# A compressed interaction network in fp32 on eight cores: one more chunk of layer 3 split, with its low part made by an accumulating transfer

## The edit

In tiles 0 to 6, chunk 2 of group (2,2) is split as well. ScalarE writes the negated rounding of its product to a buffer of its own, ZB. TensorE multiplies ZB by the negated rounded weights NH and by the weights' negated rest NL. A transfer issued by GpSimd, behind its low part of (2,3), then adds the product from ZS onto ZB, so that ZB holds the low part, and TensorE multiplies it by the rounded weights VH at the end of the layer. The product for ZS's slot waits for that transfer. W1T moves into the staging area of X.

```diff
+ADDED = 10 - G * MIXED
+ADD_NO = {(t, 2, MIXED): t for t in range(TILES - 1)}
...
+        VH, NH, NL = sb("VH", [128, OUT], f32r), sb("NH", [128, OUT], f32r), sb("NL", [128, OUT], f32r)
+        ZB = sb("ZB", [128, T], f32r)
...
+        W1T = staged[:, NP[1] + NP[2]:NP[1] + NP[2] + G, :]
...
                     if before in SPLIT_NO:
                         wait_low(dve, before)
+                    if before in ADD_NO:
+                        dve.wait_ge(added, 16 * (ADD_NO[before] + 1))
                 nc.vector.tensor_tensor(ZS[:, m % PSLOTS, :, :], h, x, ALU.mult).then_inc(product_ready, 1)
...
+            def add(g):
+                pool.wait_ge(add_high_used, ADD_NO[g] + 1)
+                nc.gpsimd.dma_start(ZB[:, :], ZS[:, SLOT_NO[g] % PSLOTS, ADDED, :], accum_op=ALU.add).then_inc(added, 16)
...
                 if g == (2, 0, 0):
                     low_weights(2)
+                    pool.wait_ge(v_high, 2)
+                    nc.gpsimd.tensor_tensor(NL[:, :], VH[:, :], WF[2][:, 2, :], ALU.subtract).then_inc(v_low, 1)
...
                                         ALU.subtract).then_inc(low_by_pool, 1)
+                if g[1:] == (2, 3) and (g[0], 2, MIXED) in ADD_NO:
+                    add((g[0], 2, MIXED))
...
                 nc.scalar.activation(ZH[:, n % HSLOTS, c, :], src, ACT.Copy).then_inc(high_ready, 1)
+                if g in ADD_NO:
+                    if ADD_NO[g] >= 1:
+                        act.wait_ge(added_used, ADD_NO[g])
+                    nc.scalar.activation(ZB[:, :], ZS[:, SLOT_NO[g] % PSLOTS, ADDED, :], ACT.Copy,
+                                         scale=-1.0).then_inc(add_high, 1)
...
+                if layer == 2:
+                    act.wait_ge(wf_loaded[2], 16)
+                    nc.scalar.activation(VH[:, :], WF[2][:, 2, :], ACT.Copy).then_inc(v_high, 1)
+                    nc.scalar.activation(NH[:, :], WF[2][:, 2, :], ACT.Copy, scale=-1.0).then_inc(v_high, 1)
...
-                chunks = range(split_chunks(*g).start)
+                chunks = range(split_chunks(*g).start - (g in ADD_NO))
...
+                if g in ADD_NO:
+                    pe.wait_ge(add_high, ADD_NO[g] + 1)
+                    if t == 0:
+                        pe.wait_ge(v_high, 2)
+                        pe.wait_ge(v_low, 1)
+                    nc.tensor.matmul(acc, NH[:, :], ZB[:, :], start=False, stop=False)
+                    nc.tensor.matmul(acc, NL[:, :], ZB[:, :], start=False, stop=False).then_inc(add_high_used, 1)
...
-                    split_low(g, ACC[BANK[t, layer]][:, :], weights_of(*g)[0], g == ENDS[t, layer])
+                    split_low(g, ACC[BANK[t, layer]][:, :], weights_of(*g)[0],
+                              g == ENDS[t, layer] and (t, layer, MIXED) not in ADD_NO)
+                if (t, layer, MIXED) in ADD_NO and g == ENDS[t, layer]:
+                    n = ADD_NO[t, layer, MIXED]
+                    pe.wait_ge(added, 16 * (n + 1))
+                    nc.tensor.matmul(ACC[BANK[t, layer]][:, :], VH[:, :], ZB[:, :], start=False,
+                                     stop=True).then_inc(added_used, 1)
```

More of the change, by code:

```diff
@@ L159, in sem @@
             return ctx.enter_context(nc.semaphore(name))
-        W1, W1T, W5 = sb("W1", [128, G, OUT]), sb("W1T", [128, G, OUT]), sb("W5", [128, OUT])
+        VH, NH, NL = sb("VH", [128, OUT], f32r), sb("NH", [128, OUT], f32r), sb("NL", [128, OUT], f32r)
+        ZB = sb("ZB", [128, T], f32r)
+        W1, W5 = sb("W1", [128, G, OUT]), sb("W5", [128, OUT])
         W1H, W1L = sb("W1H", [128, G, OUT], f32r), sb("W1L", [128, G, OUT], f32r)
@@ L206, in cin_kernel @@
         high_ready, high_used = sem("high_ready"), sem("high_used")
+        v_high, v_low = sem("v_high"), sem("v_low")
+        add_high, add_high_used = sem("add_high"), sem("add_high_used")
+        added, added_used = sem("added"), sem("added_used")
         low_by_pool, low_by_dve, low_used = sem("low_by_pool"), sem("low_by_dve"), sem("low_used")
@@ L257, in _ @@
             sp.dma_start(W1[:, :, :], w1[:, 0:G, :]).then_inc(w1_loaded, 16)
-            sp.dma_start(W1T[:, :, :], w1t).then_inc(w1_loaded, 16)
+            sp.dma_start(W1T, w1t).then_inc(w1_loaded, 16)
             for c in range(FIRST, G):
@@ L495, in high @@
                 nc.scalar.activation(ZH[:, n % HSLOTS, c, :], src, ACT.Copy).then_inc(high_ready, 1)
+                if g in ADD_NO:
[3 more added lines that the diff above has]
+                                         scale=-1.0).then_inc(add_high, 1)
             def wait_acc(t, layer):
                 last = ENDS[t, layer]
-                if last in SPLIT_NO:
+                if (t, layer, MIXED) in ADD_NO:
+                    act.wait_ge(added_used, ADD_NO[t, layer, MIXED] + 1)
+                elif last in SPLIT_NO:
                     act.wait_ge(low_used, SPLIT_NO[last] + 1)
```

## The computation

```python
# x0: (512, 32, 64); W1: (128, 32*32), W2, W3: (128, 64*32); float32
def _cin(x0, Ws, bs):
    h = x0
    outs = []
    n = len(Ws)
    for i in range(n):
        H = h.shape[1]
        Wk = Ws[i].reshape(Ws[i].shape[0], H, M)
        xk = jax.nn.relu(jnp.einsum('bhd,bmd,ohm->bod', h, x0, Wk) + bs[i][None, :, None])
        if i != n - 1:
            half = xk.shape[1] // 2
            outs.append(xk[:, :half])
            h = xk[:, half:]
        else:
            outs.append(xk)
    return jnp.concatenate([o.sum(axis=-1) for o in outs], axis=1)
```

## Where the time went without the edit

| | |
|---|---|
| two runs, us | 245.06 and 270.55 (median 257.81) |
| profiled execution, span of the slowest core, us | 241.9 (the cores: 239.4 to 241.9) |
| TensorE busy, us (share) | 227.0 (94%) |
| VectorE | 207.7 (86%) |
| GpSimd | 202.7 (84%) |
| ScalarE | 186.6 (77%) |
| chain of waits: TensorE's share | 81% |
| granted TensorE clock, mean of the slowest core | 0.986 |

### Profiler output for the unedited kernel

How to read it: one execution, slowest core, us unless ns; L and a number is a source line. 1 busy time by engine, 2 the same in 40 slices (tenths; PEclk the granted TensorE clock), 3 DMA queues, 4 the chain that set the end, 5 groups by cost and what they waited for, 6 DMA issues and landing times.

```text
span 241.9 us, 2499 instructions; the slowest of 8 cores (239.4 to 241.9 us)
## 1 busy us (share of the span) xinstructions
PE 227.0 (94%) x830; PEld 157.9 (65%) x830; DVE 207.7 (86%) x111; ACT 186.6 (77%) x276; POOL 202.7 (84%) x59
## 2 busy tenths in 40 slices
PE   7566899978999999999999999999999999999994
PEld 3212555756678776768677777768677767866871
DVE  0527989999999997999799997999799999966961
ACT  3139758796999699996989699987989698948631
POOL 1206897599999999999999999999999998998700
PEclk9989799999999999999999999999999999999999
DMA  6899990781821265022801183010101010001000
GB/s 147 259 294 369 262 326 10 200 269 45 345 47 23 66 217 173 0 53 88 320 20 43 45 295 98 0 43 0 43 3 45 0 43 3 1 0 45 0 5 5
DMA packets 7277, 25.72 MB, mean 106 GB/s; under 512 B 1632, under 2 KB 2016, under 8 KB 6368
## 3 DMA queue, kind: packets, MB, share of 16 engines
q1 hardware_dynamic: 7264, 25.57, 33.9%
HBM read 21.56 MB, written 0.07 MB: 89 GB/s over the span
## 4 chain that ended last, share of the span: by engine, by line
PE 81%; ACT 5%; issue 4%; DMA 3%; POOL 2%; DVE 2%; SPq 1%; ACTq 0%; DVEq 0%; POOLq 0%
PE ACC L649 21%; PE ACC L653 21%; PE ACC L660 21%; PE ACC L641 16%; DMA W1T<-in_w1t 3%; PE ACC L666 2%; POOL ZL L453 2%; DVE ZS L353 2%; ACT ZH L495 2%; ACT H L528 1%; ACT WH L571 1%; ACT R L545 1%; ACT HP L481 0%; DVE S L387 0%; ACT H L536 0%
## 5 line engine op out<-in xcount | busy, mean ns | idle before, releaser
L453 POOL TENSOR_TENSOR ZL<-ZS,ZH 128x2048 fp32r<-128x2048 f32 (+2 forms) x51 | 193.0, 3819 | 10.0 <-ACT ZH L495 8.9
L353 DVE TENSOR_TENSOR ZS<-HP,X 128x2048 f32<-128x2048 f32 x54 | 122.1, 2284 | 8.0 <-issue 6.3
L495 ACT ACTIVATE ZH<-ZS 128x2048 fp32r<-128x2048 f32 (+2 forms) x52 | 81.3, 1584 | 3.4 <-DVE ZS L353 3.0
L649 PE MATMUL ACC<-ZH,WH 128*128 128x512 f32 x208 | 65.9, 431 | 2.6 <-ACT ZH L495 2.6
L660 PE MATMUL ACC<-ZL,WH 128*128 128x512 f32 x208 | 59.1, 398 | 2.0 <-POOL ZL L453 2.0
L653 PE MATMUL ACC<-ZH,WL 128*128 128x512 f32 x208 | 59.1, 398 | 0.0
L649 PEld LDWEIGHTS ACC<-ZH,WH 128*128 128x128 f32 x208 | 39.5, 190 | 17.6 <-issue 8.0
L660 PEld LDWEIGHTS ACC<-ZL,WH 128*128 128x128 f32 x208 | 38.8, 187 | 12.6 <-POOL ZL L453 2.8
L653 PEld LDWEIGHTS ACC<-ZH,WL 128*128 128x128 f32 x208 | 39.6, 190 | 11.3 <-issue 1.9
L328 DVE TENSOR_TENSOR ZP<-HP,X 128x2048 f32<-128x2048 f32 x16 | 36.7, 2293 | 2.8 <-ACT HP L522 2.3
L372 DVE TENSOR_TENSOR ZL<-ZP,ZH 128x2048 fp32r<-128x2048 f32 x16 | 36.6, 2287 | 2.5 <-ACT ZH L495 2.5
(11 more groups left out here) (36 smaller groups left out, 107.1 us busy)
## 6 DMA issues: line engine op xcount, KB each, us to landing
X<-in_xrows SPq DMA_DIRECT2D x5, 2048.0 KB, 9.0
X<-in_xrows SPq DMA_DIRECT2D x2, 1280.0 KB, 11.6
X<-in_xrows SPq DMA_DIRECT2D x3, 768.0 KB, 11.9
XD<-in_xdup SPq DMA_DIRECT2D x8, 256.0 KB, 2.9
H<-H SPq DMA_DIRECT2D x15, 128.0 KB, 2.3
H<-H SPq DMA_DIRECT2D x30, 64.0 KB, 2.1
X<-in_w SPq DMA_DIRECT2D x1, 896.0 KB, 11.0
X<-in_w SPq DMA_DIRECT2D x1, 832.0 KB, 16.6
```

The lines of the kernel that those rows point to most:

```text
L353: nc.vector.tensor_tensor(ZS[:, m % PSLOTS, :, :], h, x, ALU.mult).then_inc(product_ready, 1)
L453: nc.gpsimd.tensor_tensor(ZL[:, n % LSLOTS, c, :], ZS[:, m % PSLOTS, c, :], ZH[:, n % HSLOTS, c, :], ALU.subtract).then_inc(low_by_pool, 1)
L495: nc.scalar.activation(ZH[:, n % HSLOTS, c, :], src, ACT.Copy).then_inc(high_ready, 1)
L649: nc.tensor.matmul(acc, wh[:, k, :], ZH[:, n % HSLOTS, c, :], start=(first and k == 0), stop=False)
```

## Expected

TensorE just bounds the steady part (26.8 us per tile), GpSimd as full; the new loop takes 30.6. Five tiles 19 us, last two 2.5, weights 1 to 2, less 1.1: 22 on 245.06, 267 us (252 to 286).

## Measured

New time over old: 1.099, so slower.

The changed kernel takes 269.54 us (269.20 and 269.89). The ratio of comparable runs is 1.099, with a 95% interval of 1.096 to 1.102: against 245.06 us, 24.5 us slower. The spans of the two profiled executions are as far apart, 241.9 us before and 267.4 after. The clocks of the 270.55 us run of the kernel before are not on record; in its later runs the mean granted clock of a core was either 0.97 to 1.0 or about 0.87, and what follows compares runs and cores at the higher value (in the changed kernel, whose TensorE waits more, 0.94 to 0.97) unless a sentence says otherwise.

What follows compares the result with a forecast made beforehand.

Steps and rivals of the forecast that it cites:

- The saving of 1.1 us: On TensorE, a plain chunk of 0.86 us becomes three products of 0.70: 0.16 us saved per tile, 1.1 for seven.
- A loop of 26.6 us and the landing, closed by the slot's wait: VectorE's product of (1,2) to GpSimd's low part of (2,3): 21.4 + 0.6 + 4.6 us, then issue and landing.
- Issue and landing, 4 us: GpSimd's transfer onto ZB: 2.9 us as for SyncE's 256 KB load, plus issue and addition, 4 us (3 to 6).
- A growth of 3.8 us per period, 19 for five tiles: Period per tile rises from TensorE's 26.8 us to 30.6; five tiles pay the 3.8 in full, 19 us.
- The last two tiles at 2.5 us: The last two tiles pay only a shorter wait of TensorE, some 2.5 us.
- the preparation of weights at 1 to 2: Preparing the weights on a full GpSimd costs 1 to 2 us.
- The sum, 22 us on 245.06, 267 us: All terms less the 1.1 us saved: 22 us slower, added to 245.06; 267 us, chance of slower 0.88.
- The other side: Transfers land before TensorE's low products of (2,3), nothing waits, only TensorE's saving is left: 244 us; chance of faster 0.03.

## Looking back

### Why the kernel became slower, and where the prediction was right and wrong

The main cause: an accumulating transfer of 4.5 us stands in a loop that had no slack. In the kernel before VectorE started the product of (1,2) as soon as TensorE had used the plain chunks in that slot. In the changed kernel that product waits until the transfer, which reads the slot, has landed, and GpSimd issues the transfer only behind its low part of (2,3), which depends on VectorE's products that follow (1,2). The period per tile, by GpSimd's places, rose from 26.5 to 31.2 us in five tiles, and the time from 245.06 to 269.54 us. With TensorE's wait for the transfer taken away the period stayed at 31.1 us; with VectorE's taken away it fell to 28.4 and the time to 256.84 (246.96 for the kernel before on that chip, as in the next run); with the transfer replaced by 1.3 us of GpSimd's own adding it was 28.0 us and the time 250.77; with a transfer that adds nothing and lands 1.2 us sooner the period was 1.2 us shorter.

The prediction had this loop. The step that failed is the size of its sum: the growth per tile was put at 3.8 us and was 4.5 to 4.6, and a saving of 1.1 us was counted that did not appear.

Point by point:

- The saving of 1.1 us: not seen. The prediction counted 0.86 us for a plain chunk and 0.70 for its three products. In the profile after, the first two products start 0.23 us apart (128.20 and 128.43), and the third, behind its wait for the transfer, has a record of 0.50 to 0.80 us. The saving could not appear, as TensorE no longer sets the pace, and it would have been too small in any case: with seven such transfers put into the kernel before, and nothing waiting for them, the period was 27.15 us, above TensorE's 26.8, from GpSimd's 0.6 us of issue.
- A loop of 26.6 us and the landing, closed by the slot's wait: right. From VectorE's product to GpSimd's next issue 26.6 us passed (134.59 to 161.17), and the chain of waits runs round this loop without TensorE.
- Issue and landing, 4 us: too small, it was 4.5. The prediction started from a load by SyncE's queue of the same 256 KB, 2.9 us, and added about 1 for issue and addition. The same transfer without the addition landed in 3.2 to 3.3 us; the addition itself costs 1.2. The Trainium skill, "DMA: Bandwidth & Descriptors", section "Anatomy of one DMA — SWDGE (gpsimd) path", gives 2.0 us plus the bytes at 436 GB/s for a transfer issued by GpSimd, an estimate of 2.6 us here; the traces have more, with the addition and without, and the measurement decides.
- A growth of 3.8 us per period, 19 for five tiles: this is the term that was mis-sized. Five tiles paid 22.7 us (0.6 us behind in tile 0, 23.3 in tile 5), 4.5 to 4.6 each. Half a microsecond of the miss per tile is the landing. The rest is the base: the prediction took off TensorE's 26.8 us, but the loop runs through GpSimd, which took 26.5 per tile before, as it was working off a backlog. Seen from VectorE's products of (1,2), which kept TensorE's 26.8, the period grew by only 4.4 us, but the first product was already 6.1 us late.
- The last two tiles at 2.5 us, the preparation of weights at 1 to 2: the last two paid 2.2 (25.5 at the end against 23.3). The preparation cost at most the 0.6 us by which tile 0 was late; GpSimd's subtraction of 128 columns took 0.47 us of it.
- The sum, 22 us on 245.06, 267 us: it was 24.5, 269.54 us. The direction and the mechanism held. In spans, where the loss is 25.5 us, the five tiles brought 3.7 us more than predicted and the missing saving 1.1, the preparation 0.9 less and the last two tiles 0.3 less. Against the median of 257.81 us the forecast of 267 reads as a loss of 3.6% only, where the comparable runs give 9.9%: the prediction gave a time, and should have given its ratio to the base that it added to (267 to 245.06 is 9.0%).
- The other side, that nothing waits for the transfer and the time is 244 us: that condition was not met, and even with it met there would have been a loss and no gain. With the whole split and neither engine waiting for the transfer, cores at the higher clock still took 3.3 us longer than in the kernel before (244.7 against 241.4, medians); with the transfers alone in the kernel before it took 248.07 us against 246.96.
- What the prediction did not see is the second loop, TensorE's products of the rounding, the transfer, TensorE's last product: 28.4 us. The prediction counted TensorE's wait for the last two tiles alone. The second loop cost nothing while the longer one ruled, and it is why a buffer of its own for the transfer's source saved little more than half of the loss: by the median core 11.2 us were left of 24.7.

### What to carry to other kernels

Before a buffer's reader is made a transfer, follow the buffer's next writer: if the transfer is issued late in an engine's order and the next writer comes early in VectorE's, the latency comes on top of the work in between, here 4.5 us on 26.7 in every period. Add up each loop that the new semaphores close (work between two places and the latency) and compare it with the present period; the longest is the new period. The wait that one sees first need not be the one in it: here TensorE waited for the transfer too, 15.0 us in all, and with that wait taken away the period stayed at 31.1 us. Cutting the longest loop gives back only the distance to the next one, here 31.2 to 28.4, then to 27.2 to 27.4.

### What the runs showed of the hardware

- Accumulation in a transfer costs time: 256 KB from SBUF onto SBUF, issued by GpSimd, landed in 4.5 us (3.3 to 4.5 on one core) with the addition and in 3.2 (2.3 to 3.5) without. The issue's row on GpSimd was 0.89 us long (0.84 to 0.98) against 0.57, but GpSimd's next subtraction started 0.6 us behind the start of the issue in both cases (130.00 and 130.60; 126.74 and 127.33). GpSimd needed 1.3 us to add the same 128x512 elements itself.
- A wait can cost TensorE clock as well. Stretches of the changed kernel around one wait (columns as in the first line):

```profile
core 3: us, PE busy (x) PEld busy (x) DVE busy (x) ACT busy (x) POOL busy (x), PEclk, DMA share, GB/s
130.00:134.50 4.50, 1.85 (x8) 1.14 (x7) 0.00 (x0) 3.87 (x4) 4.50 (x3) 0.96 0.63 118
134.50:137.50 3.00, 2.99 (x7) 2.41 (x8) 2.91 (x3) 2.16 (x15) 3.00 (x2) 0.50 0.01 3
137.50:145.00 7.50, 7.50 (x31) 5.70 (x31) 7.50 (x4) 4.28 (x7) 5.38 (x3) 0.99 0.00 0
```

  TensorE had stood for 2.65 us, and for the 3 us behind it the granted clock was 0.50, the lower of its two levels, 1.2 GHz; so it was behind the waits of 2.73 and 2.91 us (103.5 to 106.5 and 166 to 169). Behind the wait of 1.52 us (197 to 200) it stayed at 1.00, and in the kernel before it was 1.00 in all of the steady part. This agrees with the Trainium skill, "TensorE: Matmul & The Clock Gate", section "What's actually happening", by which the reduced clock is the resting state and activity lifts it. Here it cost the period next to nothing, since TensorE was not in the loop that ruled: without that wait the period was 31.1 us instead of 31.2.
- Where TensorE does not set the pace its clock matters little: with TensorE's wait taken away alone, the cores of one die had a mean granted clock of 0.87 and those of the other 0.98, and the medians of their spans were 264.6 and 264.7 us. In the kernel before, where TensorE does set it, cores at 0.87 took about 259 us and cores at 0.98 about 242.
